# New order lists for all engines of an attention and expert kernel: gate biases, weight sums and half the weight parts later

## What was changed

The four lists are replaced; the jobs in them are the same. `bl` moves from between `ql.A` and `q2.A` to between `lo.2` and `on.0`; `ws.0` to `ws.3` from around `Kl.1` to behind `pr.B.7`; `hi.2`, `hi.3`, `lo.4` to `lo.7` into the routing; some dummy products move to the very start. Behind them nearly every list is interleaved a little otherwise. A wait is added in `query_sin` for half A, since TensorE now makes `r.A` ahead of `q.A`. The core of the diff:

```diff
 TENSOR_ORDER = """
-xt.B xt.A idle.0.2 q.B k r.B q.A r.A v idle.0.7 K.0 pr.B.0 pr.B.1 idle.0.3 K.1 M.0.0 M.0.1 idle.0.6 pr.B.2 M.0.2 M.0.3 pr.B.3
-M.0.4 pr.B.4 M.0.5 pr.B.5 pr.B.6 pr.B.7 M.0.6 M.0.7 M.1.0 flip pr.A.0 pr.A.1 spread pr.A.2 pr.A.3 pr.A.4 M.1.1 pr.A.5 T.0 M.1.2
-M.1.3 pr.A.6 pr.A.7 M.1.4 idle.0.2 M.1.5 S.0.3.0 M.1.6 S.0.3.1 M.1.7 S.0.0.0 M.2.0 S.0.0.1 S.0.1.0 M.2.1 S.0.1.1 M.2.2 S.0.2.0
...
+idle.0.2 idle.0.7 xt.B xt.A q.B k r.B v idle.0.3 r.A q.A K.0 pr.B.0 pr.B.1 K.1 M.0.0 idle.0.6 M.0.1 M.0.2 pr.B.2 pr.B.3 M.0.3
+pr.B.4 M.0.4 pr.B.5 M.0.5 pr.B.6 M.0.6 pr.B.7 M.0.7 pr.A.0 M.1.0 pr.A.1 M.1.1 M.1.2 M.1.3 M.1.4 pr.A.2 M.1.5 M.1.6 idle.0.2
+pr.A.3 idle.0.2 idle.0.1 M.1.7 M.2.0 flip pr.A.4 pr.A.5 spread pr.A.6 T.0 pr.A.7 M.2.1 M.2.2 S.0.3.0 M.2.3 S.0.3.1 M.2.4 S.0.0.0
...
 SCALAR_ORDER = """
-xc.B xc.A k0 q0.B k1 vv q1.B q0.A Kl.0 pr.B.0 pr.B.1 q1.A ws.0 Kl.1 ws.1 pr.B.2 ws.2 pr.B.3 pr.B.4 ws.3 pr.B.5 pr.B.6 pr.B.7
-pr.A.0 pr.A.1 pr.A.2 pr.A.3 pr.A.4 pr.A.5 mT.0 pr.A.6 pr.A.7 E.0.3.0 E.0.3.1 E.0.0.0 E.0.0.1 E.0.1.0 E.0.1.1 E.0.2.0 mT.1 E.0.2.1
-E.1.3.0 E.1.3.1 E.1.0.0 hi.0 E.1.0.1 E.1.1.0 mT.2 E.1.1.1 E.1.2.0 E.1.2.1 hi.1 E.2.2.0 E.2.2.1 E.2.0.0 hi.2 E.2.0.1 hi.3 mT.3
...
+xc.B xc.A vv k0 q0.B k1 q1.B Kl.0 pr.B.0 q0.A pr.B.1 Kl.1 q1.A pr.B.2 pr.B.3 pr.B.4 pr.B.5 pr.B.6 pr.B.7 ws.0 ws.1 pr.A.0 ws.2
+ws.3 pr.A.1 pr.A.2 pr.A.3 pr.A.4 pr.A.5 pr.A.6 mT.0 pr.A.7 E.0.3.0 E.0.3.1 E.0.0.0 E.0.0.1 E.0.1.0 E.0.1.1 mT.1 E.0.2.0 E.0.2.1
...
+oc.1 E.5.0.0 E.5.0.1 mT.7 E.6.0.0 onT.1 E.6.0.1 oc.2 x2.0 E.7.0.0 E.7.0.1 onT.2 x2.1 oc.3 hi.2 lexp.0 x2.2 onT.3 hi.3 RG.0.0
...
 VECTOR_ORDER = """
-st.B st.A av.B av.A xn.B xn.A qc.B kc qs.B ka qa.B qc.A kl qs.A ql.B k2 qa.A q2.B ql.A Kh.0 bl q2.A Kh.1 M.0.0 M.0.1 M.0.2 M.0.3
-M.0.4 M.0.5 wm M.0.6 wtop M.0.7 wsc cut.0 M.1.0 M.1.1 mH.0 M.1.2 M.1.3 M.1.4 M.1.5 M.1.6 M.1.7 M.2.0 cut.1 M.2.1 M.2.2 mH.1 M.2.3
...
-M.5.0 cut.4 M.5.1 M.5.2 mH.4 M.5.3 M.6.0 cut.5 M.6.1 lo.2 cut.6 mH.5 lo.3 lo.4 mH.6 lo.5 lo.6 on.0 M.7.0 M.7.1 lo.7 cut.7 x1.0
...
+st.B av.B st.A av.A xn.B xn.A kc qc.B ka qs.B qa.B kl qs.A ql.B k2 qc.A q2.B qa.A Kh.0 ql.A Kh.1 M.0.0 q2.A M.0.1 M.0.2 M.0.3
+M.0.4 M.0.5 M.0.6 M.0.7 M.1.0 M.1.1 M.1.2 M.1.3 M.1.4 M.1.5 cut.0 wm M.1.6 wtop M.1.7 wsc M.2.0 mH.0 M.2.1 M.2.2 M.2.3 cut.1
...
+cut.4 M.5.1 M.5.2 M.5.3 cut.5 M.6.0 mH.4 lo.0 M.6.1 cut.6 lo.1 mH.5 M.7.0 mH.6 lo.2 bl on.0 M.7.1 cut.7 lo.3 x1.0 on.1 mH.7
+x2n.0 x1.1 on.2 x2n.1 x1.2 lg.0 x2n.2 on.3 cs.0 rt.0 x1.3 lg.1 x2n.3 lg.2 cs.1 x2l.3 rt.1 lg.3 lo.4 cs.2 cs.3 rt.2 lo.5 bi.0
+rt.3 bi.1 lo.6 lo.7 AC.0 bi.2 AC.1 bi.3 AD.0 AC.2 AC.3 AD.1 AD.2 AC.4 AD.3 AC.5 AC.6 AD.4 AC.7 AD.5 AC.8 AC.9 AD.6 AD.7 AC.10
...
             def query_sin(h):
                 dve.wait_ge(con_in, 16)
+                if h == "A":
+
+                    dve.wait_ge(done["q.A"], 1)
                 dve.wait_ge(done[f"r.{h}"], 1)
```

More of the change, by code:

```diff
@@ L61 @@
 TENSOR_ORDER = """
-xt.B xt.A idle.0.2 q.B k r.B q.A r.A v idle.0.7 K.0 pr.B.0 pr.B.1 idle.0.3 K.1 M.0.0 M.0.1 idle.0.6 pr.B.2 M.0.2 M.0.3 pr.B.3
-M.0.4 pr.B.4 M.0.5 pr.B.5 pr.B.6 pr.B.7 M.0.6 M.0.7 M.1.0 flip pr.A.0 pr.A.1 spread pr.A.2 pr.A.3 pr.A.4 M.1.1 pr.A.5 T.0 M.1.2
-M.1.3 pr.A.6 pr.A.7 M.1.4 idle.0.2 M.1.5 S.0.3.0 M.1.6 S.0.3.1 M.1.7 S.0.0.0 M.2.0 S.0.0.1 S.0.1.0 M.2.1 S.0.1.1 M.2.2 S.0.2.0
-M.2.3 T.1 M.2.4 S.0.2.1 M.2.5 idle.0.2 S.1.3.0 S.1.3.1 M.2.6 S.1.0.0 M.2.7 idle.0.1 M.3.0 S.1.0.1 S.1.1.0 M.3.1 S.1.1.1 M.3.2
@@ L66 @@
[L66 to L69, removed]
@@ L70 @@
-idle.4.4 y.3 U.0.0 G.0.0 U.1.0 G.1.0 lg.1 lg.2 x2.3 rT.0 lg.3 U.0.1 G.0.1 U.1.1 G.1.1 bi.0 U.2 G.2 U.3 rT.1 G.3 U.4 bi.1 G.4 D.0
-rT.2 rT.3 U.5 G.5 bi.2 bi.3 U.6 G.6 D.1 D.2 D.3 U.7 D.4 U.8 G.7 D.5 G.8 U.9 D.6 G.9 U.10 D.7 G.10 U.11 D.8 G.11 U.12 D.9 G.12 U.13
-D.10 G.13 U.14 D.11 G.14 U.15 D.12 G.15 D.13 D.14 D.15
+idle.0.2 idle.0.7 xt.B xt.A q.B k r.B v idle.0.3 r.A q.A K.0 pr.B.0 pr.B.1 K.1 M.0.0 idle.0.6 M.0.1 M.0.2 pr.B.2 pr.B.3 M.0.3
+pr.B.4 M.0.4 pr.B.5 M.0.5 pr.B.6 M.0.6 pr.B.7 M.0.7 pr.A.0 M.1.0 pr.A.1 M.1.1 M.1.2 M.1.3 M.1.4 pr.A.2 M.1.5 M.1.6 idle.0.2
@@ new lines @@
+pr.A.3 idle.0.2 idle.0.1 M.1.7 M.2.0 flip pr.A.4 pr.A.5 spread pr.A.6 T.0 pr.A.7 M.2.1 M.2.2 S.0.3.0 M.2.3 S.0.3.1 M.2.4 S.0.0.0
+M.2.5 S.0.0.1 S.0.1.0 M.2.6 S.0.1.1 M.2.7 M.3.0 T.1 S.0.2.0 M.3.1 M.3.2 S.0.2.1 S.1.3.0 T.2 S.1.3.1 S.1.0.0 M.3.3 M.3.4 S.1.0.1
+M.3.5 S.1.1.0 M.3.6 S.1.1.1 M.3.7 V.0.0 S.1.2.0 M.4.0 S.1.2.1 M.4.1 S.2.2.0 M.4.2 S.2.2.1 S.2.0.0 M.4.3 S.2.0.1 M.5.0 T.3 V.0.1
+S.2.1.0 M.5.1 M.5.2 S.2.1.1 S.3.2.0 M.5.3 S.3.2.1 M.6.0 M.6.1 S.3.0.0 S.3.0.1 T.4 V.0.2 V.0.3 T.5 S.3.1.0 S.3.1.1 M.7.0 S.4.1.0
@@ new lines @@
+S.4.1.1 V.1.0 T.6 V.1.1 S.4.0.0 oT.0 S.4.0.1 S.5.1.0 S.5.1.1 M.7.1 onT.0 V.1.2 S.5.0.0 S.5.0.1 y.0 S.6.0.0 oT.1 S.6.0.1 T.7
+V.2.0 onT.1 V.2.1 y.1 x2.0 S.7.0.0 S.7.0.1 idle.3.2 oT.2 idle.3.7 onT.2 idle.3.3 x2.1 y.2 V.3.0 lg.0 oT.3 x2.2 onT.3 idle.4.5
+y.3 G.0.0 lg.1 U.0.0 G.1.0 lg.2 U.1.0 x2.3 rT.0 idle.4.2 idle.4.4 lg.3 G.0.1 G.1.1 U.0.1 U.1.1 bi.0 rT.1 G.2 U.2 G.3 U.3 G.4
+bi.1 rT.2 U.4 rT.3 U.5 G.5 bi.2 bi.3 D.0 U.6 D.1 G.6 G.7 D.2 D.3 U.7 U.8 G.8 G.9 D.4 U.9 D.5 U.10 D.6 U.11 G.10 D.7 G.11 G.12
@@ L73 @@
+U.12 D.8 D.9 U.13 D.10 G.13 G.14 D.11 U.14 D.12 U.15 G.15 D.13 D.14 D.15
 """.split()
 SCALAR_ORDER = """
-xc.B xc.A k0 q0.B k1 vv q1.B q0.A Kl.0 pr.B.0 pr.B.1 q1.A ws.0 Kl.1 ws.1 pr.B.2 ws.2 pr.B.3 pr.B.4 ws.3 pr.B.5 pr.B.6 pr.B.7
-pr.A.0 pr.A.1 pr.A.2 pr.A.3 pr.A.4 pr.A.5 mT.0 pr.A.6 pr.A.7 E.0.3.0 E.0.3.1 E.0.0.0 E.0.0.1 E.0.1.0 E.0.1.1 E.0.2.0 mT.1 E.0.2.1
-E.1.3.0 E.1.3.1 E.1.0.0 hi.0 E.1.0.1 E.1.1.0 mT.2 E.1.1.1 E.1.2.0 E.1.2.1 hi.1 E.2.2.0 E.2.2.1 E.2.0.0 hi.2 E.2.0.1 hi.3 mT.3
-E.2.1.0 E.2.1.1 mT.4 E.3.2.0 E.3.2.1 E.3.0.0 E.3.0.1 oc.0 mT.5 E.3.1.0 E.3.1.1 E.4.1.0 E.4.1.1 mT.6 E.4.0.0 E.4.0.1 E.5.1.0
@@ new lines @@
+ws.3 pr.A.1 pr.A.2 pr.A.3 pr.A.4 pr.A.5 pr.A.6 mT.0 pr.A.7 E.0.3.0 E.0.3.1 E.0.0.0 E.0.0.1 E.0.1.0 E.0.1.1 mT.1 E.0.2.0 E.0.2.1
+E.1.3.0 E.1.3.1 E.1.0.0 E.1.0.1 E.1.1.0 E.1.1.1 mT.2 E.1.2.0 E.1.2.1 E.2.2.0 hi.0 E.2.2.1 mT.3 E.2.0.0 E.2.0.1 E.2.1.0 E.2.1.1
+E.3.2.0 hi.1 E.3.2.1 E.3.0.0 mT.4 E.3.0.1 oc.0 E.3.1.0 mT.5 E.3.1.1 E.4.1.0 mT.6 E.4.1.1 E.4.0.0 E.4.0.1 E.5.1.0 onT.0 E.5.1.1
+oc.1 E.5.0.0 E.5.0.1 mT.7 E.6.0.0 onT.1 E.6.0.1 oc.2 x2.0 E.7.0.0 E.7.0.1 onT.2 x2.1 oc.3 hi.2 lexp.0 x2.2 onT.3 hi.3 RG.0.0
@@ L84 @@
+RU.0.0 RG.1.0 x2.3 lexp.1 lexp.2 RU.1.0 rT.0 RG.0.1 RG.1.1 RU.0.1 RU.1.1 lexp.3 rT.1 RG.2 RU.2 RG.3 RU.3 GL.0 rT.2 rT.3 GL.1
+RU.4 RG.4 RG.5 GL.2 GL.3 RU.5 RU.6 RG.6 RG.7 GL.4 GL.5 RU.7 GL.6 RU.8 RG.8 GL.7 RU.9 RG.9 GL.8 GL.9 RG.10 RU.10 GL.10 RU.11
+RU.12 RG.11 RG.12 GL.11 RU.13 GL.12 RG.13 GL.13 RG.14 RU.14 GL.14 RU.15 RG.15 GL.15
 """.split()
 VECTOR_ORDER = """
-st.B st.A av.B av.A xn.B xn.A qc.B kc qs.B ka qa.B qc.A kl qs.A ql.B k2 qa.A q2.B ql.A Kh.0 bl q2.A Kh.1 M.0.0 M.0.1 M.0.2 M.0.3
-M.0.4 M.0.5 wm M.0.6 wtop M.0.7 wsc cut.0 M.1.0 M.1.1 mH.0 M.1.2 M.1.3 M.1.4 M.1.5 M.1.6 M.1.7 M.2.0 cut.1 M.2.1 M.2.2 mH.1 M.2.3
@@ L89 @@
-M.2.4 M.2.5 M.2.6 M.2.7 M.3.0 cut.2 M.3.1 M.3.2 mH.2 M.3.3 M.3.4 M.3.5 lo.0 lo.1 M.3.6 M.3.7 M.4.0 cut.3 M.4.1 M.4.2 mH.3 M.4.3
-M.5.0 cut.4 M.5.1 M.5.2 mH.4 M.5.3 M.6.0 cut.5 M.6.1 lo.2 cut.6 mH.5 lo.3 lo.4 mH.6 lo.5 lo.6 on.0 M.7.0 M.7.1 lo.7 cut.7 x1.0
-on.1 x2n.0 mH.7 x1.1 on.2 x2n.1 x1.2 x2n.2 lg.0 on.3 cs.0 rt.0 x1.3 x2n.3 lg.1 lg.2 cs.1 x2l.3 cs.2 lg.3 rt.1 cs.3 rt.2 rt.3 AC.0
-AC.1 bi.0 bi.1 AC.2 AC.3 bi.2 bi.3 AD.0 AC.4 AD.1 AC.5 AD.2 AC.6 AD.3 AD.4 AD.5 AC.7 AD.6 AC.8 AD.7 AC.9 AD.8 AC.10 AD.9 AC.11
@@ L93 @@
-AD.10 AC.12 AD.11 AC.13 AD.12 AC.14 AD.13 AC.15 AD.14 AD.15
+st.B av.B st.A av.A xn.B xn.A kc qc.B ka qs.B qa.B kl qs.A ql.B k2 qc.A q2.B qa.A Kh.0 ql.A Kh.1 M.0.0 q2.A M.0.1 M.0.2 M.0.3
+M.0.4 M.0.5 M.0.6 M.0.7 M.1.0 M.1.1 M.1.2 M.1.3 M.1.4 M.1.5 cut.0 wm M.1.6 wtop M.1.7 wsc M.2.0 mH.0 M.2.1 M.2.2 M.2.3 cut.1
+M.2.4 M.2.5 M.2.6 M.2.7 mH.1 cut.2 M.3.0 M.3.1 M.3.2 M.3.3 M.3.4 M.3.5 mH.2 M.3.6 M.3.7 M.4.0 M.4.1 M.4.2 cut.3 M.4.3 M.5.0 mH.3
+cut.4 M.5.1 M.5.2 M.5.3 cut.5 M.6.0 mH.4 lo.0 M.6.1 cut.6 lo.1 mH.5 M.7.0 mH.6 lo.2 bl on.0 M.7.1 cut.7 lo.3 x1.0 on.1 mH.7
@@ L94 @@
+x2n.0 x1.1 on.2 x2n.1 x1.2 lg.0 x2n.2 on.3 cs.0 rt.0 x1.3 lg.1 x2n.3 lg.2 cs.1 x2l.3 rt.1 lg.3 lo.4 cs.2 cs.3 rt.2 lo.5 bi.0
+rt.3 bi.1 lo.6 lo.7 AC.0 bi.2 AC.1 bi.3 AD.0 AC.2 AC.3 AD.1 AD.2 AC.4 AD.3 AC.5 AC.6 AD.4 AC.7 AD.5 AC.8 AC.9 AD.6 AD.7 AC.10
+AD.8 AD.9 AC.11 AD.10 AC.12 AD.11 AC.13 AD.12 AC.14 AD.13 AC.15 AD.14 AD.15
 """.split()
 POOL_ORDER = """
-pw.B pw.A pad sel.0.0 sel.0.1 sel.1.0 sel.1.1 sel.2.0 sel.2.1 rs.0 sel.3.0 x2l.0 rs.1 sel.3.1 x2l.1 rs.2 x2l.2 rs.3 MN.0 MN.1 MN.2
-MN.3 MN.4 MN.5 MN.6 MN.7 MN.8 MN.9 MN.10 MN.11 MN.12 MN.13 MN.14 MN.15
+pw.B pw.A sel.0.0 sel.0.1 sel.1.0 sel.1.1 pad sel.2.0 sel.2.1 rs.0 sel.3.0 rs.1 sel.3.1 x2l.0 x2l.1 rs.2 x2l.2 rs.3 MN.0 MN.1
@@ L99 @@
+MN.2 MN.3 MN.4 MN.5 MN.6 MN.7 MN.8 MN.9 MN.10 MN.11 MN.12 MN.13 MN.14 MN.15
 """.split()
```

## The computation

```python
x = x + attention(layernorm(x))      # 8 x 512 tokens of width 128; 16 heads of 8, 4 key heads, RoPE, causal
x = x + experts(layernorm(x))        # 16 experts, top 4 by router logits, softmax over the chosen four
# experts:
gu   = einsum('th,ehf->tef', x, gate_up_proj) + gate_up_bias
gate = minimum(gu[..., ::2], 7);  up = clip(gu[..., 1::2], -7, 7)
act  = (up + 1) * gate * sigmoid(1.702 * gate)
out  = einsum('te,teh->th', scores, einsum('tei,eih->teh', act, down_proj) + down_bias)
```

## Where the time went without the edit

| | before |
|---|---|
| time, median of 3 runs | 125.52 us (125.04 to 126.12) |
| profiled execution: its time / span of its slowest core | 126.37 / 124.4 us |
| PE / DVE / ACT / POOL busy | 105.9 / 93.1 / 87.1 / 41.4 us |
| spans of the 8 cores | 121.7 to 124.4 us |
| mean granted TensorE clock by core | 0.943 to 0.969 |

### Profiler output for the unedited kernel

The page is one execution under the profiler, slowest core; times in us unless marked ns, Lnnn a source line. Parts: engine busy times, 40 slices in busy tenths (PEclk is TensorE's granted clock), DMA queues, the critical chain, the costliest instruction groups (busy, mean ns, idle before and its releaser), DMA issues.

```text
span 124.4 us, 2210 instructions; the slowest of 8 cores (121.7 to 124.4 us)
## 1 busy us (share of the span) xinstructions
PE 105.9 (85%) x748; PEld 61.6 (50%) x748; DVE 93.1 (75%) x272; ACT 87.1 (70%) x165; POOL 41.4 (33%) x50
## 2 busy tenths in 40 slices
PE   5798800799999999997999988979999999999860
PEld 1266500467633434443324546553559776767750
DVE  0749302955999999999998757797549997878881
ACT  4026408465879999978868734779999699999900
POOL 6900000000030303012435442127868467767500
PEclk9999995559999999999999999986999999999999
DMA  2999977000000000000000000000000000000002
GB/s 70 182 296 349 321 210 285 8 0 0 5 0 0 5 0 0 0 5 0 0 0 0 0 0 5 0 3 0 0 0 5 0 0 0 0 3 8 0 0 84
DMA packets 2603, 5.74 MB, mean 46 GB/s; under 512 B 656, under 2 KB 2080, under 8 KB 2336
## 3 DMA queue, kind: packets, MB, share of 16 engines
q1 hardware_dynamic: 2592, 5.60, 15.3%
HBM read 5.33 MB, written 0.26 MB: 45 GB/s over the span
## 4 chain that ended last, share of the span: by engine, by line
PE 42%; DVE 35%; DMA 11%; SPq 4%; issue 3%; POOL 1%; DVEq 0%
PE ps_s L592 16%; DVE negmax L907 16%; DMA gub_s<-gate_up_b 11%; PE ps_m L644 5%; DVE Qs L914 3%; PE ps_o L534 3%; PE ps_s L473 3%; PE ps_x L644 3%; DVE gu_lo L899 3%; PE ps_o L644 2%; DVE acc L1006 2%; PE ps_s L520 2%; PE ps_m L493 1%; DVE mcast L919 1%; PE ps_x L546 1%
## 5 line engine op out<-in xcount | busy, mean ns | idle before, releaser
L392 POOL TENSOR_SCALAR low<-low 128x512 f32<-128x512 f32 x16 | 23.7, 1484 | 13.9 <-ACT low L771 13.8
L377 POOL TENSOR_SCALAR_AFFINE_SELECT probs<-probs 128x1024 f32<-128x1024 f32 x8 | 9.0, 1124 | 51.5 <-ACT probs L725 51.4
L725 ACT ACTIVATE probs<-ps_s 128x512 f32<-128x512 f32 x40 | 21.5, 602 | 1.8 <-PE ps_s L520 1.6
L592 PE MATMUL ps_s<-x2hl,gu_hi 128*128 128x512 f16 (+2 forms) x72 | 20.4, 371 | 0.4 <-DVE x2hl L874 0.4
L907 DVE TENSOR_REDUCE negmax<-ps_m 128x1 f32<-128x512 f32 (+3 forms) x30 | 18.3, 635 | 1.6 <-PE ps_m L493 1.5
L771 ACT ACTIVATE low<-ps_s,up_b,w_neg 128x512 f32<-128x512 f32 (+2 forms) x18 | 13.0, 724 | 3.1 <-PE ps_s L592 3.1
L473 PE MATMUL ps_s<-q_parts,selq_s 128*128 128x256 bf16 x42 | 7.9, 335 | 7.1 <-DVE Ks L862 7.1
L761 ACT ACTIVATE glu<-ps_s,gate_b,w_neg 128x512 f32<-128x512 f32 (+2 forms) x18 | 13.0, 722 | 0.6
L592 PE MATMUL ps_s<-x2hl,gu_lo 128*128 128x512 f16 (+2 forms) x36 | 13.1, 369 | 0.0
L994 DVE SCALAR_TENSOR_TENSOR acts<-low,glu 128x512 f32<-128x512 f32 x16 | 10.9, 684 | 2.8 <-ACT glu L776 2.8
L520 PE MATMUL ps_s<-Qs,Ks 128*128 128x512 bf16 x40 | 12.8, 381 | 0.3 <-DVE Qs L914 0.2
(11 more groups left out here) (170 smaller groups left out, 190.9 us busy)
## 6 DMA issues: line engine op xcount, KB each, us to landing
gu_s<-gate_up SPq DMA_DIRECT2D x1, 2048.0 KB, 14.4
dn_s<-down SPq DMA_DIRECT2D x1, 1024.0 KB, 15.7
selq_s<-sel_q SPq DMA_DIRECT2D x1, 768.0 KB, 8.2
con<-consts SPq DMA_DIRECT2D x1, 640.5 KB, 5.8
X<-x SPq DMA_DIRECT2D x2, 128.0 KB, 2.2
out<-y_out SPq DMA_DIRECT2D x4, 64.0 KB, 1.6
selk_s<-sel_k SPq DMA_DIRECT2D x1, 192.0 KB, 5.8
w_s<-w_qkv SPq DMA_DIRECT2D x1, 176.0 KB, 3.7
```

The lines of the kernel that those rows point to most:

```text
L392: pool.first(g.tensor_scalar(low[:, e % RING], low[:, e % RING], 2 * LIMIT, None, ALU.min)).then_inc(clip_done, 1)
L592: last = pe.first(mm(bank[:, at], w[:, e, which, :], x2hl[:, xp, at], start=(k == 0), stop=(k == 2)))
L725: act.first(a.activation(probs[:, slot(t, j), kk, half, :], ps_s[:, s % SCORE_BANKS, :], ACT.Exp)).then_inc(exp_done, 1)
```

## On the chip

The kernel now needs 8.2% less time.

The new lists take 115.51 us (115.36 to 115.90, 4 runs) against 125.82 us (125.04 to 126.17, 4 runs): a ratio of 0.918, interval 0.915 to 0.921, 10.3 us off. The slowest core's span falls from 124.4 to 114.0 us, and all eight cores from 121.7 to 124.4 down to 112.4 to 114.0.

What follows compares the result with a forecast made beforehand. It took the path as one 13.96 us bias transfer, then VectorE's maxima end to end to about 61 us. Terms: 7.5 + 1.5 + 0.7 - 1.5 = 8.2 us off, 125.5 to 117.3 us, range 114.3 to 121.0.

Steps and rivals of the forecast that it cites:

- Standstill: Before the maxima: without the wait for transfers, key copies run at about 14 us, maxima start near 15, not 22.4; 7.5 us off.
- That nothing else holds the maxima once both are moved: Ahead of the maxima: with biases and weight sums moved later, nothing there needs their transfers; part of the 7.5 us.
- Weight parts: Four of eight weight remainders, 2.7 us, leave VectorE's full stretch for routing; counted 1.5 us off, ScalarE then being fuller.
- Crowding of copies and routing: Weight sums run among working copies and later parts crowd the routing: 1.5 us given back.
- Clock: The half-clock stretch behind the standstill, 0.58 from 20 to 30 us, should shrink: 0.7 us off.
- The way to the other side: Low TensorE clock over pairs and first maxima, late weight sums delaying maxima: 8.2 us gain lost plus 1.5, 127 us; slower 0.03.

## Afterwards

### Why the prediction was right, and where its sum was not

The forecast was 117.3 us in a range of 114.3 to 121.0, faster with a chance of 0.93; measured were 115.51 us, 10.3 us off where the sum had 8.2.

The main cause is the standstill ahead of the maxima. On VectorE the gate biases stood ahead of a query part and a key half, on ScalarE the weight sums ahead of a key copy, and both waited for transfers landing at 18.5 and 21.0 us. With both put back into the new lists the kernel took 122.30 us: by ratios 6.2 of the 10.3 us. Each engine took its list in order, so work that was ready stood behind work that was not. The Trainium skill says as much in "PSUM — Partial Sum Buffer", section "Engine vs sequencer instructions": the queues of ScalarE, VectorE and GpSimd are strictly first in, first out. The traces agree: VectorE idle 7.44 us, with a query part behind the biases that ran the moment they were done.

*Standstill, forecast 7.5 us.* Right mechanism, too large: the first maximum moved from 22.2 to 16.1 us, 6.0 us, not to 15. The prediction also read the chain of waits as the transfer with VectorE's maxima right behind it. Between the two stood 6.4 us of TensorE on core 2, with a clock of 0.58 from 20 to 30 us:

```profile
22.45 0.82 PE ps_s L473 x3
...
28.86 0.68 DVE negmax L907
```

*That nothing else holds the maxima once both are moved.* This step was too short. Moved in the old lists, the biases alone gave 1.1 us (125.12), the sums alone cost 4.4 us (130.52), and both together took 123.33 us once and 125.19 to 125.33 us three times, where the kernel before took 126.27. TensorE's old list had five query pairs ahead of the next maximum's scores; the banks that they write to are freed by ScalarE, which was summing weights, and VectorE lost 3.4 to 4.0 us there. With the pairs spread among the maxima, much as the new list has them, 121.73 us. The gain of the standstill is thus a joint one of three lists. The prediction counted it for the two moves and had the rest of the lists as small change.

*Weight parts, forecast 1.5 us net of 2.7.* Too small: with them put back early in the new lists the kernel took 118.22 us, 2.1 us more by ratio, and the stretch from the first to the last maximum 2.2 us more. The prediction halved them because ScalarE looked as full, but two high parts left ScalarE's stretch with them. In the new kernel's chain of waits VectorE's work there runs nearly end to end, so most of what left it came off; which of the two engines' relief paid was not tested apart.

*Crowding of copies and routing, forecast 1.5 us back.* Not seen: from the last maximum to the first expert product it is 13.8 us before and after, and from there to the last down product 42.5 before and 40.9 after. Some 0.5 us of that is the clock: the kernel before has a low stretch at about 81 to 87 us on five cores, which take 42.5 us, and the three others take 42.0. That it can be lost was shown: with biases, sums and parts all later in the old lists that stretch was 45.3 us and the kernel took 125.9 us. There the first down product stood earlier, and TensorE waited 1.67 us in front of it.

*Clock, forecast 0.7 us.* About right, by comparison of cores and not by a run of its own: before, two cores had a mean clock of 0.83 from 20 to 30 us and took 40.3 us from the first to the last maximum, the six others had 0.58 to 0.66 and took 40.7 to 41.6. After, no core has a slice below nine tenths between 20 us and the outputs. But four cores have 0.72 from 14 to 20 us and take 38.5 to 38.6 us from the first to the last maximum, the four others 37.4. The low stretches came behind gaps of TensorE, 7.13 us before and 1.32 us in the new kernel; the gap of 1.32 us is on all eight cores, the low stretch behind it on four. The two levels are 1.2 and 2.4 GHz; the Trainium skill, "TensorE: Matmul & The Clock Gate", section "What's actually happening", has the lower as that of an idle array, which fits these gaps.

*What the sum had no term for: the clock at the very start.* From 8 to 11 us, 17 of the 48 cores profiled with the old lists (as they were, or with some jobs moved) had a mean clock of 0.50 to 0.82; of the 24 with the new lists none was below 1.00. The standstill hid this: in the kernel before, the two such cores started the maxima at 21.5 and 22.1 us, the six others at 21.4 to 22.9. With both waits moved and the pairs spread in the old lists, the three such cores started them at 18.3 to 18.4 us and had spans of 119.6 to 119.7 us, the five others started at 16.0 to 17.1 and had 117.8 to 118.4. The new lists put dummy products at the very start; that these keep the clock up is not shown, as no run moved them alone.

*The way to the other side, 127 us,* had TensorE fall to the low clock over the first maxima, and the late sums hold up the maxima. The first came on four cores of the new kernel and cost those about 1.1 us. The second did not come in the new lists; in the old ones it did (130.52 us).

So about 6.2 us are the two waits, 2.1 the weight parts, and the 1.5 us of the expert products is read from the marks alone; no run tested which part of the new order of gates, ups and downs makes it. The pieces need not add up exactly, since each was taken out with the others in place. That the sum came as near as it did is in part luck: 1.5 us too much for the standstill stood against 1.5 us given back for a crowding that turned out as 1.5 us gained.

### What to carry to other kernels

A chain of waits names the last releaser only: before moving what it names, look on every engine for a second wait that ends a little earlier, and move both. Work that ran inside a standstill was free, so when the standstill goes, that work needs a new place, and the lists of the engines that feed and free its banks have to be re-ordered with it. Where an engine is full from one mark to another, moving work out of that stretch can pay most of its duration (here 2.2 us of 2.7), as long as nothing at its new place stands behind it.

### What was not expected of the hardware

A VectorE operation on 16 elements per partition took 1.06 us instead of 0.17. Timelines of VectorE and of GpSimd in the new kernel (core 4):

```profile
53.44 1.06 DVE L871 TENSOR_SCALAR gate_b<-gub_s 128x16 f32<-128x16 f32 x1
54.41 0.16 DVE L872 TENSOR_SCALAR up_b<-gub_s 128x16 f32<-128x16 f32 x1
```

```profile
53.05 1.42 POOL L377 TENSOR_SCALAR_AFFINE_SELECT probs<-probs 128x1024 f32<-128x1024 f32 x1 [4.64 <-ACT probs L725]
```

It ended at 54.50 us, when GpSimd's select ended at 54.47; the same operation on the second table right behind took 0.16. All eight cores show it, with ends 0.02 to 0.03 us apart. With biases, sums and weight parts later in the old lists the operation started later in a select and took 0.62 to 0.63 us, again ending with it; where no select ran beside it, it took 0.16 to 0.18 us. The biases at their new place thus take 0.98 and 0.07 us of the chain, where they took 0.17 and 0.08 before. With the weight parts put back early in the new lists the operation escaped, at 0.16 us, but a weight remainder met a select in its place and took 1.62 us instead of 0.74. The Trainium skill, "SBUF — State Buffer", section "Terms", has VectorE and GpSimd share one pair of ports, held by one of them for a whole instruction; these rows agree with it.
